# Mixer loop: roots and scan ones move into PSUM banks

## The diff under test

Five factors or sums change their place. The roots and reciprocals of the first norm's variance and of h's squares go to bank 2, where their sums land, and that of q's squares to bank 3, each written over its sum; k's stays in SBUF, in a tile of half the size. The root and reciprocal of the second norm go to bank 2 as well. TensorE's sums wait for the consumers of the earlier factor in place of its root. The scans read an f32 row of ones from bank 3 in place of a bf16 one in SBUF: ScalarE copies it there once per block at step 3, when q has been normed. The first block's scans had read ones from bank 2, and still do.

```diff
-        RD = sb("RD", [P, 2, T], F32)
+        RD = sb("RD", [P, T], F32)
...
-        DEV = {VAR: RD[:, 0, :], HSQ: RD[:, 0, :], KSQ: RD[:, 1, :], QSQ: HR[:]}
+        DEV = {VAR: R_BANK[VAR][:], HSQ: R_BANK[HSQ][:], KSQ: RD[:, :], QSQ: R_BANK[QSQ][:]}
...
-        C_BANK, RUN_BANK = bank[6], bank[2]
+        C_BANK, RUN_BANK = bank[6], [bank[2], R_BANK[QSQ]]
...
-                        pe.wait_ge(root[0], 2 * b + 1)
+                        pe.wait_ge(scaled, DT * (b + 1))
...
-                    pe.wait_ge(root[FAMILY[kind]], 2 * b)
                     if kind == QSQ and early(b):
                         pe.wait_ge(q_norm, DT)
-                    if kind == MEAN and not (isinstance(b, int) and b <= 2):
-                        pe.wait_ge(n_root, b - 2)
+                    elif kind == QSQ:
+                        pe.wait_ge(v_run, DT * b)
+                    elif isinstance(b, int) and b == 2:
+                        pe.wait_ge(v_run, DT)
+                    else:
+                        pe.wait_ge(hn_ready, DT * (b - 2))
+                        pe.wait_ge(n_scaled, DT * (b - 2))
...
-                    pe.wait_ge(root[0], 2 * NB if isinstance(b, int) and b == NB - 2 else 2 * (b + 3))
+                    pe.wait_ge(hn_ready, DT * (NB - 2) if isinstance(b, int) and b == NB - 2 else DT * (b + 1))
...
-                nc.scalar.activation(RS2[:], N_BANK[:], ACT.Sqrt, bias=eps[:, 0:1]).then_inc(n_root, 1)
+                nc.scalar.activation(N_BANK[:], N_BANK[:], ACT.Sqrt, bias=eps[:, 0:1]).then_inc(n_root, 1)
...
+            def s2_ones(b):
+                if isinstance(b, int) and b == 1:
+                    act.wait_ge(root[1], 4)
+                else:
+                    act.wait_ge(q_norm, DT * (b + 1))
+                nc.scalar.activation(RUN_BANK[1][:], run[:], ACT.Copy).then_inc(run_ready, 1)
...
                     if s2 and j == 3:
+                        s2_ones(b + 1)
                         s2_exp_q(b + 1)
...
-                    if first:
-                        dve.wait_ge(run_ready, 1)
-                    nc.vector.tensor_tensor_scan(buf[:, c, :], RUN_BANK[:] if first else run[:], buf[:, c, :],
+                    dve.wait_ge(run_ready, b + 1)
+                    nc.vector.tensor_tensor_scan(buf[:, c, :], RUN_BANK[0 if first else 1][:], buf[:, c, :],
...
-                nc.vector.reciprocal(RS2[:], RS2[:]).then_inc(n_recip, 1)
+                nc.vector.reciprocal(N_BANK[:], N_BANK[:]).then_inc(n_recip, 1)
...
-                    nc.vector.scalar_tensor_tensor(X2[:, c, :], X2[:, c, :], mod[:, CB][:, c:c + 1], RS2[:],
+                    nc.vector.scalar_tensor_tensor(X2[:, c, :], X2[:, c, :], mod[:, CB][:, c:c + 1], N_BANK[:],
```

More of the change, by code:

```diff
@@ L160, in mixer @@
         EARLY_DEV = {(VAR, 0): bank[2][:], (VAR, 1): O_BANK[1][:], (KSQ, 0): O_BANK[0][:], (QSQ, 0): R_BANK[QSQ][:],
-                     (HSQ, 0): LATE[2], (HSQ, 1): SQ2[:, 1, :]}
-        C_BANK, RUN_BANK = bank[6], bank[2]
+                     (HSQ, 0): LATE[2], (HSQ, 1): SQ2[:, 1, :], (QSQ, 1): HR[:]}
+        C_BANK, RUN_BANK = bank[6], [bank[2], R_BANK[QSQ]]
         EH = [LATE[1], SQ2[:, 0, :]]
@@ L1034, in _ @@
             act.wait_ge(root[0], 3)
-            nc.scalar.activation(RUN_BANK[:], run[:], ACT.Copy).then_inc(run_ready, 1)
+            nc.scalar.activation(RUN_BANK[0][:], run[:], ACT.Copy).then_inc(run_ready, 1)
             sqrt(KSQ, 0)
```

## What the kernel has to compute

```python
h = _layernorm(x) * (1 + ca) + sa
# mixer: _rms(x) = x * rsqrt(mean(x*x) + EPS)
q, k, v = split(_rms(h) @ w_qkv.T, 3)
q = _rms(q); k = _rms(k)
w = exp(k)
y = sigmoid(q) * (cumsum(w * v) / (cumsum(w) + 1e-06))
u, g = split(y @ w_swiglu.T, 2)
x = x + ga * (h + (u * silu(g)) @ w_out.T)
h = _layernorm(x) * (1 + cb) + sb      # the second norm, n_... in the kernel
# then x = x + gb * ffn(h)
```

## Where the time went without the edit

| what | value |
|---|---|
| time, median of 3 | 1965.1 us |
| profiled execution | 1963.88 us, span 1962.1 us, granted clock 0.991 |
| PE busy | 1874.0 us, 96% of the span |
| DVE busy | 1418.3 us, 72% |
| ACT busy | 927.9 us, 47% |
| POOL busy | 919.0 us, 47% |
| DVE reciprocal, SBUF tile RD (L1190) | 3345 ns |
| DVE multiply X by RD, SBUF (L1194) | 799 ns |
| DVE multiply K or Q by a bank, first blocks (L1194) | 681 ns |
| ACT copies `run` into a bank | once, ahead of the loop |

### Profiler output for the unedited kernel

One profiled execution on the slowest core, in us unless ns is written; L12 is line 12 of the kernel. 1 busy time (PEld: TensorE's weight loads), 2 busy tenths in 40 slices (PEclk: granted clock), 3 DMA queues, 4 the chain that ended last, 5 costly groups with the idle time before them and its releaser, 6 DMA issues. The chain is left out here.

```text
span 1962.1 us, 25494 instructions
## 1 busy us (share of the span) xinstructions
PE 1874.0 (96%) x8382; PEld 828.6 (42%) x8382; DVE 1418.3 (72%) x1785; ACT 927.9 (47%) x1419; POOL 919.0 (47%) x644
## 2 busy tenths in 40 slices
PE   6898999999999999999999999999999999999796
PEld 2343444444444444444444444444444444444342
DVE  6989758767866876886786685654667766776865
ACT  6753344235334424523533431221676676676574
POOL 2646434223424423422432331311677877878675
PEclk9999999999999999999999999999999999999999
DMA  8311220210202112021110121213301011011011
GB/s 306 129 43 54 97 69 11 87 60 24 78 11 69 60 40 69 11 86 56 28 66 24 48 67 32 87 47 123 118 23 65 1 65 66 16 48 43 1 44 64
DMA packets 71157, 119.55 MB, mean 61 GB/s; under 512 B 5008, under 2 KB 32656, under 8 KB 69648
## 3 DMA queue, kind: packets, MB, share of 16 engines
q1 hardware_dynamic: 71056, 118.40, 18.2%
HBM read 80.11 MB, written 38.27 MB: 60 GB/s over the span
## 5 line engine op out<-in xcount | busy, mean ns | idle before, releaser
L728 PE MATMUL bank<-Y,wsw 128*128 128x512 f16 x3072 | 686.6, 379 | 21.0 <-ACT late L934 11.8
L1133 POOL TENSOR_TENSOR late<-late 128x512 f16<-128x512 f32 x128 | 183.6, 1434 | 620.6 <-ACT late L942 619.9
L728 PEld LDWEIGHTS bank<-Y,wsw 128*128 128x128 f16 x3072 | 298.2, 98 | 392.8 <-DVE late L1194 15.3
L2111 DVE SCALAR_TENSOR_TENSOR f_A<-bank,gu_s,f_A 128x512 f32<-128x512 f32 x352 | 260.0, 742 | 170.2 <-ACT f_A L1930 158.5
L705 PE MATMUL bank<-late,wout 128*128 128x512 f16 x1536 | 354.9, 381 | 6.4 <-POOL wout L1167 4.7
L2005 POOL TENSOR_TENSOR f_A<-f_A 128x512 f32<-128x512 f32 x176 | 259.7, 1476 | 127.2 <-DVE f_A L2111 127.0
L1930 ACT ACTIVATE f_A<-bank,gu_s 128x512 f32<-128x512 f32 x338 | 231.4, 686 | 159.3 <-PE bank L1862 141.6
L1821 PE MATMUL bank<-f_HH,f_down_hi 128*128 128x512 f16 x704 | 266.8, 380 | 10.0 <-POOL f_HH L2022 9.8
L705 PEld LDWEIGHTS bank<-late,wout 128*128 128x128 f16 x1536 | 150.5, 98 | 196.8 <-issue 17.2
L655 PE MATMUL bank<-H,wqkv 128*128 128x512 f16 x1008 | 225.8, 382 | 4.1 <-ACT H L795 4.1
L1194 DVE TENSOR_TENSOR late<-late,bank 128x512 f32<-128x512 f32 x128 | 87.4, 683 | 196.8 <-PE bank L728 191.1
(11 more groups left out here) (219 smaller groups left out, 2172.3 us busy)
## 6 DMA issues: line engine op xcount, KB each, us to landing
X<-xT SPq DMA_DIRECT2D x14, 1024.0 KB, 5.5
room<-packed SPq DMA_DIRECT2D x48, 176.0 KB, 2.5
h_scratch<-X SPq DMA_DIRECT2D x8, 1024.0 KB, 4.4
f_X<-x_scratch SPq DMA_DIRECT2D x8, 1024.0 KB, 5.6
x_scratch<-X SPq DMA_DIRECT2D x28, 256.0 KB, 2.5
h_scratch<-SQ SPq DMA_DIRECT2D x28, 256.0 KB, 2.6
outT<-f_X SPq DMA_DIRECT2D x7, 1024.0 KB, 4.2
room<-wswT SPq DMA_DIRECT2D x4, 1024.0 KB, 5.8
```

Source lines behind the costliest of these rows:

```text
L728: mm = nc.tensor.matmul(out[:], wsw[:, pw, k, col:col + P], Y[:, px, k, :], start=(k == 0 and pw == 0 and px == 0), stop=(k == DT - 1 and ...
L1133: nc.gpsimd.tensor_tensor(UG[:, j % 2, 1, :], G, UG[:, j % 2, 0, :], ALU.subtract).then_inc(UG_low, 1)
L2111: nc.vector.scalar_tensor_tensor(a, EV[ev_bank(j, m, steps)][:], gu_s[:, which * I_T + j, g:g + 1], a, ALU.mult, ALU.add).then_inc(by_dve, 1)
```

## Expected

The prediction took TensorE, busy 96% of the span, to bound the mixer. With no gain in the loop, first-iteration waits shrinking by 0.83, about 1 and about 3 us gave 5 us once: 1960 us, range 1955 to 1965.5.

## Measured

About level: a run takes 0.25% less time than it did.

The kernel after takes 1960.71 us (median of 8 runs, 1957.37 to 1961.98) against 1964.58 us (8 runs, 1963.39 to 1968.07) for the kernel before. The ratio is 0.9975, with a 95% interval of 0.9964 to 0.9985, so the gain is about 4.9 us, between 2.9 and 7.1.

What follows compares the result with a forecast made beforehand.

Steps and rivals of the forecast that it cites:

- The hardware loop gains nothing: Hardware loop: no gain expected, as the 1.76 us silu wait hangs on the second norm, whose operations keep their length.
- The copy of ones costs nothing: ScalarE at step 3: the copy adds some 0.6 us, where the output matmuls have about 2 us to spare.
- The first iteration, 5 us: First iteration: three TensorE waits of 1.28, 0.83 and 4.68 us shrink by 5 us in all, once.
- the one for a hidden product behind the K scans: First iteration: K scans of 1.2 us bring the hidden product almost 2 us sooner, so the 0.83 us wait goes.
- the one for GpSimd's low part: First iteration: of TensorE's 1.28 us wait about 1 us goes, as GpSimd is less held up.
- the one for the split of the output weights: First iteration: of TensorE's 4.68 us wait about 3 us goes; the split starts sooner and runs beside shorter scans.
- Slower by a wait in every iteration: Copy of ones on TensorE's path, 0.6 us in each of seven iterations, splits no sooner: about 1969 us; slower, chance 0.06.

## Afterwards

### Why the prediction was right, with two terms mis-sized

**The main cause.** The kernel gains because the eight scans of the first iteration no longer have both their inputs in SBUF while GpSimd adds squares and splits weights beside them. With this alone, on the kernel before, the time was 1959.05 us against 1965.53, and TensorE went from its first SwiGLU matmul of the first iteration to that of the next in 173.75 us against 179.67; with all of the change except this, that stretch stayed at 179.67 us and the time did not fall (1969.82 us). The four V scans fell from 2502 to 1264 ns each, and GpSimd's split of the output weights, which TensorE waited for, from 4.96 to 4.07 us. An f32 row of ones in SBUF left the V scans at 2504 ns and the time at 1965.95 us, so it is the place of the ones and not their type. With the K scans alone reading from a bank, the time was 1964.0 us and the stretch 178.92, so they do not suffice; the V scans alone were not run.

**What blocks what.** In the traces the two engines hold each other up by whole instructions. In the kernel before, the third V scan took 5.00 us: it began at 164.00 us, inside GpSimd's split (162.96 to 167.92), and ended about a microsecond after the split did. The fourth, beside which GpSimd was idle, took 1.25 us, also with its ones in SBUF. All four took 9.78 us, and take 4.80 from the bank. The Trainium skill, "SBUF — State Buffer", section "Who interferes with whom", says that "A DVE instruction with two SBUF inputs contends with a GpSimd instruction that reads SBUF", and that one with at most one SBUF input, outside the two-port performance modes, does not. The trace agrees: a scan with its ones in a bank took 1.26 to 1.27 us beside a GpSimd that was busy nearly throughout, and GpSimd's split beside it took 4.07 us in place of 4.96.

**The hardware loop gains nothing: right.** The prediction held that the loop's path is the second norm (root, reciprocal, scaling, split, table load, silu) and that none of it gets shorter in a bank. The silu wait went from 1.76 to 1.74 us, and two loop iterations from 328.34 to 328.29 us, although the loop's scans fell from 1744 and 1564 ns to 1275 and 1263 and its products from 799 to 677. VectorE is done sooner and only waits longer for TensorE: ahead of the loop's hidden products, 114.2 us between 300 and 1100 us where it was 95.9.

**The copy of ones costs nothing: right.** ScalarE takes 0.60 us for it at step 3, and TensorE has no wait at that step in the loop. The forecast had named one way to end slower, the copy on TensorE's path in each iteration at 0.6 us; that did not come about.

**The first iteration, 5 us: right in sum, not term by term.** Three waits of TensorE were to shrink: the one for a hidden product behind the K scans, by all of its 0.83 us; the one for GpSimd's low part, by about 1 of 1.28; and the one for the split of the output weights, by about 3 of 4.68. The first two are gone altogether. The hidden product came 3.1 us sooner, counted from the first SwiGLU matmul, and not almost 2: the forecast took the K scans at 1745 ns, a mean that also counts two faster scans of the next iteration, while those of the first iteration took 1984 ns and fell to 1273. Of the third wait, 2.03 us went and 2.65 stay. The split did end 4.3 us sooner, counted from the first SwiGLU matmul (48.9 us after it in place of 53.2), but TensorE came to it 2.1 us sooner as well, so the term was a microsecond too large. The three waits gave 4.14 us. Two gains were not in the sum. The wait for a later silu shrank from 1.50 to 0.73 us, because VectorE's modulation sums came earlier, and with them the weight split on ScalarE that waits for them and stands ahead of that silu. And TensorE's clock gave 0.85 us net. In all, the stretch from the first SwiGLU matmul to that of the next iteration is 5.96 us shorter, the mixer 6.1 us, and the timed gain is 4.9 us (2.9 to 7.1). The time, 1960.71 us, lies 0.7 us from the 1960 forecast. That closeness is luck in part: a term too large was made up for by gains that the forecast had not counted, one of them from the clock. With only the K scans in a bank the clock and the later silu went the other way: three groups of matmuls behind a wait ran slow where the kernel before has one, and of 3.56 us saved at the same three waits 0.75 us were left.

**Slower by a wait in every iteration: did not occur.** Without the first iteration's part, the change did take 1969.82 us, near the 1969 forecast if the copy of ones reached TensorE's path in every iteration, but its trace does not show that: its mixer was as long as before (1250.70 against 1250.87 us), and its feed-forward part, which the change does not touch, had an idle 3.62 us of VectorE that the profile gives no cause for.

### What to carry to other kernels

Where two engines hold each other up, look for the stretch in which the slower partner ends a wait of the engine that bounds the kernel. Here that was one iteration of eight, and one constant row moved to a bank for eight scans brought as much as the whole change (1959.05 us against 1960.71). Moving an operand out of SBUF helped both partners here, the V scans from 2502 to 1264 ns and GpSimd's split from 4.96 to 4.07 us: count what the other engine gets back, and who waits for it. And when a wait shrinks, count the waits ahead of it too: the waiting engine also comes sooner.

### What the runs showed of the hardware that was not expected

The contention does not vanish; it moves. With the scans out of the way, the next VectorE operation with two SBUF inputs, `K` with `Q`, meets GpSimd's next split. VectorE's timeline in the kernel after:

```profile
163.83 7.75 DVE L1318 SCALAR_TENSOR_TENSOR K<-Q,K 128x512 f32<-128x512 f32 x4
```

and GpSimd's:

```profile
165.92 4.51 POOL L1181 TENSOR_TENSOR wsw<-X,wsw 128x2048 f16<-128x2048 f32 x1
```

These four products took 2.48 us before, and 7.75 now, 5.27 more, beside the end of a low part and a split of 4.51. Before, it was GpSimd that stood: its low part, begun at 171.50 us while the same products ran (171.17 to 173.65), took 3.77 us where 1.15 is usual. The change cost nothing here, as the modulation sums behind the products still ended sooner, 58.5 us after the first SwiGLU matmul in place of 66.1.

The length of a wait alone does not tell what TensorE's clock does after it. Twelve matmuls behind a wait of 2.42 us took 2.76 us in the kernel before and 4.45 us at a mean granted clock of 0.60 in the kernel after; behind 2.65 us they ran at 1.00 (2.4 GHz), and behind 4.68 us at 0.50 (1.2 GHz).
